# First layer of an eight-core transformer kernel: the order of ScalarE's, VectorE's and TensorE's work in its first, steady and last group

**Trace summary.** The page is one execution under the profiler, slowest core; times in us unless marked ns, Lnnn a source line. Parts: engine busy times, 40 slices in busy tenths (PEclk is TensorE's granted clock), DMA queues, the critical chain, the costliest instruction groups (busy, mean ns, idle before and its releaser), DMA issues.

```text
span 548.4 us, 9632 instructions; the slowest of 8 cores (542.1 to 548.4 us)
## 1 busy us (share of the span) xinstructions
PE 507.4 (93%) x3304; PEld 429.0 (78%) x3304; DVE 419.6 (77%) x879; ACT 297.4 (54%) x803; POOL 327.0 (60%) x490
## 2 busy tenths in 40 slices
PE   7799798998999999899899899879999999999893
PEld 6588787886887888788788788767998986777672
DVE  2568867987987986986986987757978549888685
ACT  3467656655755755655755665641212348887420
POOL 0659998998965954972941950894965849211010
PEclk8789898999999999999999999979999998999998
DMA  7265132313221120320220220133031313000001
GB/s 149 95 153 172 59 102 74 112 59 108 85 96 37 62 96 1 96 69 30 76 78 1 78 78 0 48 107 97 2 124 50 112 64 114 4 1 4 1 0 38
DMA packets 13007, 37.45 MB, mean 68 GB/s; under 512 B 1824, under 2 KB 2080, under 8 KB 12832
## 3 DMA queue, kind: packets, MB, share of 16 engines
q1 hardware_dynamic: 12960, 36.85, 21.8%
HBM read 36.32 MB, written 0.52 MB: 67 GB/s over the span
## 4 chain that ended last, share of the span: by engine, by line
PE 71%; DVE 15%; ACT 8%; issue 3%; DMA 2%; SPq 0%; DVEq 0%; ACTq 0%
PE bank L522 19%; PE bank L524 18%; PE bank L523 18%; PE bank L891 4%; PE bank L877 3%; ACT work L1080 3%; PE bank L917 2%; DMA stage<-in_w_q 2%; PE bank L676 2%; ACT pT_hl L1080 2%; DVE work L1427 1%; DVE work L1426 1%; DVE q_hl L1399 1%; ACT q_hl L1080 1%; DVE work L1424 1%
## 5 line engine op out<-in xcount | busy, mean ns | idle before, releaser
L428 POOL CAST wq_h<-stage 128x256 fp32r<-128x256 f32 x92 | 48.9, 532 | 82.9 <-PE bank L524 72.3
L1080 ACT ACTIVATE work<-bank 64x512 f32<-64x512 f32 (+3 forms) x105 | 60.7, 579 | 48.1 <-PE bank L524 38.7
L430 POOL TENSOR_TENSOR wo_l<-stage,wo_h 128x256 fp32r<-128x256 f32 x96 | 78.6, 818 | 7.7
L430 POOL TENSOR_TENSOR wq_l<-stage,wq_h 128x256 fp32r<-128x256 f32 x92 | 76.6, 833 | 7.4
L522 PE MATMUL bank<-xT_h,wq_h 128*128 128x512 f32 (+1 forms) x200 | 73.8, 369 | 0.8 <-DVE wq_l L1399 0.8
L524 PE MATMUL bank<-xT_h,wq_l 128*128 128x512 f32 (+1 forms) x200 | 71.9, 359 | 0.0
L523 PE MATMUL bank<-xT_l,wq_h 128*128 128x512 f32 (+1 forms) x200 | 71.9, 359 | 0.0
L522 PE MATMUL bank<-wo_h,aT_h 128*128 128x512 f32 x152 | 61.5, 404 | 0.4 <-DVE aT_l L1399 0.4
L428 POOL CAST wo_h<-stage 128x256 fp32r<-128x256 f32 x96 | 57.1, 595 | 6.9 <-PE bank L524 6.9
L523 PE MATMUL bank<-wo_l,aT_h 128*128 128x512 f32 x152 | 60.1, 395 | 0.0
L524 PE MATMUL bank<-wo_h,aT_l 128*128 128x512 f32 x152 | 60.0, 395 | 0.0
(11 more groups left out here) (165 smaller groups left out, 1429.1 us busy)
## 6 DMA issues: line engine op xcount, KB each, us to landing
stage<-in_w_o SPq DMA_DIRECT2D x16, 512.0 KB, 3.5
stage<-in_w_q SPq DMA_DIRECT2D x14, 512.0 KB, 3.6
stage<-in_w_kv SPq DMA_DIRECT2D x16, 256.0 KB, 2.7
stage<-in_w_down SPq DMA_DIRECT2D x4, 512.0 KB, 3.5
probs<-in_xT SPq DMA_DIRECT2D x4, 256.0 KB, 6.5
stage<-in_w_q SPq DMA_DIRECT2D x4, 256.0 KB, 8.9
xn<-in_x SPq DMA_DIRECT2D x1, 1024.0 KB, 9.2
stage<-in_w_up0a SPq DMA_DIRECT2D x2, 512.0 KB, 4.9
```

Of the source, the lines that this page charges most:

```text
L428: nc.gpsimd.tensor_copy(w_h[key][:, piece], raw).then_inc(s_high, 1)
L430: last = nc.gpsimd.tensor_tensor(w_l[key][:, piece], raw, word(w_h[key][:, piece]), ALU.subtract)
L1080: return nc.scalar.activation(dst, src, ACT.Copy)
```

**Timings so far.**

- time, median of 3 runs: 549.07 us (548.58 to 550.55)
- profiled execution: its time, its span on the slowest core: 550.37 us, 548.4 us
- spans of the eight cores: 542.1 to 548.4 us
- busy share of the span: TensorE, VectorE, ScalarE, GpSimd: 93%, 77%, 54%, 60%
- chain that ended last: TensorE 71%, VectorE 15%, ScalarE 8%, issue 3%, DMA 2%
- steps 0 to 8 of the first layer: about 0 to 380 us of the span

**Task.**

```python
q = _rope((x @ wq).reshape(B, S, 32, 128), pos)
k = _rope((x @ wk).reshape(B, S, 8, 128), pos)
v = (x @ wv).reshape(B, S, 8, 128)
qg = q.reshape(B, S, 8, 4, 128)
scores = jnp.einsum('bqhgd,bshd->bhgqs', qg, k) * sm_scale
allowed = (j <= i) & (j > i - 128)
attn = softmax(where(allowed, scores, neg), axis=-1)
out = jnp.einsum('bhgqs,bshd->bqhgd', attn, v).reshape(B, S, 4096)
x = _layernorm(x + out @ wo)
...
```

**Modification.** Only the order of work within the engines' streams changes; one small bias operation moves from step 0 to step 2. In step 0 (`not back`), TensorE does `scores(2)` ahead of `k(1)`, and ScalarE and VectorE are ordered anew. In the steps after it ScalarE does `pT_high(n, 0)` ahead of `swap(n, 4)` and `aT_high(n, 0)` ahead of `exps(3)`, and VectorE does `accumulate(1)` ahead of `pT_low(n, 0)`, `merge(3)` ahead of `accumulate(3)` and `pT_low(n, 1)` ahead of `pT_mask(n, 2)`. In the last step (`not front`), TensorE does `wo_chunk(0)`, the first part of the output projection, ahead of `pv(n1, 1)`.

```diff
--- before.py
+++ after.py
@@ -743,9 +743,9 @@
                     q(0, 3)
                     v(0)
                     transposes(0, 0)
+                    scores(2)
                     k(1)
                     v_transposes()
-                    scores(2)
                     q(1, 0)
                     transposes(0, 1)
                     scores(3)
@@ -755,13 +755,13 @@
                     return
                 if front and n > 1:
                     k(n)
-                pv(n1, 1)
-                if front and n > 1:
-                    q(n, 0)
                 if not front:
                     wo_chunk(0)
                     for t in HALF_TILES[1]:
                         wo_last(t, (0,))
+                pv(n1, 1)
+                if front and n > 1:
+                    q(n, 0)
                 transposes(n1, 3)
                 pv(n1, 2)
                 if front:
@@ -1155,34 +1155,35 @@
                     first_queries_high(1)
                     swap(0, 1)
                     high(0, 0)
+                    high(0, 1)
                     swap(0, 2)
-                    high(0, 1)
                     high(0, 2)
                     exps(0)
                     swap(0, 3)
                     exps(1)
-                    swap(0, 4)
                     scale_probs(0, 0)
                     high(0, 3)
+                    swap(0, 4)
                     v_copy()
                     pT_high(0, 0)
                     scale_probs(0, 1)
+                    exps(2)
                     v_high()
                     high(0, 4)
-                    exps(2)
                     swap(1, 0)
                     pT_high(0, 1)
                     scale_probs(0, 2)
+                    swap(1, 1)
                     exps(3)
                     aT_high(0, 0)
                     high(1, 0)
                     pT_high(0, 2)
+                    scale_probs(0, 3)
                     return
-                if n == 1:
-                    swap(1, 1)
                 if front and n > 1:
                     swap(n, 0)
-                scale_probs(n1, 3)
+                if 1 < n < GROUPS:
+                    scale_probs(n1, 3)
                 aT_high(n1, 1)
                 if front:
                     if n > 1:
@@ -1203,16 +1204,18 @@
                 scale_probs(n, 0)
                 high(n, 3)
                 exps(1)
+                pT_high(n, 0)
                 swap(n, 4)
-                pT_high(n, 0)
+                scale_probs(n, 1)
                 v_high()
-                scale_probs(n, 1)
                 exps(2)
                 high(n, 4)
                 scale_probs(n, 2)
                 pT_high(n, 1)
+                aT_high(n, 0)
                 exps(3)
-                aT_high(n, 0)
+                if n == LAST:
+                    scale_probs(n, 3)
                 pT_high(n, 2)
 
             def ffn_tanh(f, m):
@@ -1508,42 +1511,31 @@
                     merge(1)
                     invert_sums(0, 0)
                     rotate(0, 3)
-                    rotate(0, 4)
                     invert_sums(0, 1)
                     rot_low(0, 3)
                     pT_mask(0, 0)
                     merge(2)
+                    rotate(0, 4)
                     v_low()
                     rot_low(0, 4)
+                    invert_sums(0, 2)
                     pT_low(0, 0)
                     pT_mask(0, 1)
+                    merge(3)
                     rotate(1, 0)
-                    invert_sums(0, 2)
-                    merge(3)
                     pT_low(0, 1)
+                    invert_sums(0, 3)
                     pT_mask(0, 2)
                     aT_low(0, 0)
                     rot_low(1, 0)
-                    invert_sums(0, 3)
                     pT_low(0, 2)
                     return
-                if n > 1:
-                    invert_sums(n1, 3)
-                    aT_low(n1, 0)
+                if not front:
                     pT_low(n1, 2)
-                    if front:
-                        rotate(n, 0)
-                aT_low(n1, 1)
-                if front and n > 1:
-                    rot_low(n, 0)
-                pT_mask(n1, 3)
-                if front:
-                    rotate(n, 1)
-                pT_low(n1, 3)
-                if front:
-                    rot_low(n, 1)
-                aT_low(n1, 2)
-                if not front:
+                    pT_mask(n1, 3)
+                    aT_low(n1, 1)
+                    pT_low(n1, 3)
+                    aT_low(n1, 2)
                     aT_low(n1, 3)
                     accumulate(0)
                     accumulate(1)
@@ -1552,6 +1544,19 @@
                     accumulate(2)
                     accumulate(3)
                     return
+                if n > 1:
+                    invert_sums(n1, 3)
+                    aT_low(n1, 0)
+                    pT_low(n1, 2)
+                    rotate(n, 0)
+                aT_low(n1, 1)
+                if n > 1:
+                    rot_low(n, 0)
+                pT_mask(n1, 3)
+                rotate(n, 1)
+                pT_low(n1, 3)
+                rot_low(n, 1)
+                aT_low(n1, 2)
                 rotate(n, 2)
                 merge(0)
                 aT_low(n1, 3)
@@ -1562,20 +1567,24 @@
                 accumulate(0)
                 pT_mask(n, 0)
                 rot_low(n, 3)
-                pT_low(n, 0)
                 invert_sums(n, 1)
                 accumulate(1)
+                pT_low(n, 0)
                 merge(2)
+                rotate(n, 4)
                 v_low()
-                rotate(n, 4)
+                rot_low(n, 4)
                 invert_sums(n, 2)
-                rot_low(n, 4)
                 accumulate(2)
                 pT_mask(n, 1)
+                merge(3)
                 accumulate(3)
-                merge(3)
+                if n == LAST:
+                    aT_low(n, 0)
+                pT_low(n, 1)
+                if n == LAST:
+                    invert_sums(n, 3)
                 pT_mask(n, 2)
-                pT_low(n, 1)
 
             def ln_tile_stats(k, t):
 
@@ -1772,7 +1781,7 @@
             dve.wait_ge(s_rope, 16 * N_ROPE)
             for n in range(GROUPS + 1):
                 l0_step(n)
-                if n == 0:
+                if n == 2:
                     dve.wait_ge(s_const, 16 * N_CONST)
                     nc.vector.tensor_scalar(hb12_t[:, :], b12_t[:, :], 0.5, None, ALU.mult).then_inc(s_hb, 1)
             transpose_x(0)
```

**Forecast.** TensorE was taken to bound the first layer, with only its idle time and reduced clock to win. The terms 11 + 2.5 + 1 + 3 = 17.5 us came off 549.1, giving 531.6 us, range 525.5 to 540.0.

**Outcome.** Run time went down by 4.1%.

| | before | after |
|---|---|---|
| time, median | 549.42 us (548.58 to 550.55) | 527.04 us (525.82 to 527.19) |
| ratio, 95% interval | 1 | 0.9589 (0.9574 to 0.9603) |
| profiled execution: its time, its span on the slowest core | 550.37 us, 548.4 us | 527.16 us, 525.2 us |
| spans of the eight cores | 542.1 to 548.4 us | 521.6 to 525.2 us |

The kernel is 22.4 us faster. On the page of after the busy times of VectorE and ScalarE are the old ones within 1.4 us, and TensorE's matmul rows are 8.8 us shorter in sum.

A forecast was written before the change was run, and what follows sets the result against it.

The forecast's parts named there:

- over 2 us sooner: Steps 1 to 7: with pT_high(0) ahead of the swap, rot_low(4) ends over 2 us sooner and both TensorE waits should close.
- I count 11 of the 13.2 us: Steps 1 to 7: TensorE's waits for queries (10.2 us) and scaled probabilities (3.0 us); 11 us of them counted as won.
- the clock of 0.95 behind step 0: After step 0's wait the clock averages 0.95 over 50 us, 2.5 us lost; 1 us counted as won.
- 2.5 us of wait and 1 of clock: Step 0: moving the fourth head's scaling and late reciprocal wins 2.5 us of TensorE's 3.0 us wait; clock afterwards 1 us.
- wo_chunk(0) fills the wait: Last step: wo_chunk(0) fills pv(1)'s 2.7 us wait for pT_low(1); 1.5 us of idle and 1.5 us of clock counted.
- The way to slower: exps(3) behind aT_high(0) makes seven groups each 1 us late while old waits stay: 556 us; chance of slower 0.02.

**Why the prediction was right in direction and main mechanism, and where its terms were off.**

The prediction forecast 531.6 us (525.5 to 540.0) and a faster kernel. Measured were 527.04 us, 22.4 us less than before where 17.5 were forecast. The time fell inside the range, but the largest term was too small, and the terms of the first and the last group named causes that the runs don't bear out.

**Main cause.** In the seven steady groups ScalarE no longer waits for the fourth query projection (`swap(n, 4)`) with the copy of head 0's transposed probabilities (`pT_high(n, 0)`) standing behind it. That exchange of two neighbours on ScalarE, made alone in the old kernel, took 16.3 of the 22.4 us: 532.99 us, with the period of a group (the time from the value transposes of one step to those of the next) down from 43.40 to 41.16 us, where the changed kernel has 40.93 us. With it alone put back in the changed kernel the period rose to 42.05 us and the time to 536.45 us. VectorE's new order of the steady steps, made alone in the old kernel, also gave 42.05 us and 538.68 us: it shortens the same path, so the two don't add up. The prediction named the pair and its path: ScalarE idle, VectorE idle behind it, the query's low part late, TensorE waiting. The path was right: the low part starts 6.46 us after the value transposes instead of 9.13, which is the "over 2 us sooner" of the prediction.

**The step that failed: the size of the steady gain, "I count 11 of the 13.2 us".** The steady groups gave 7 x 2.47 = 17.3 us. The 13.2 us were summed from the waits of TensorE's matmul rows (1.40 + 0.39 = 1.79 us in step 7) and then discounted. The weight-load rows (PEld) of the kernel before show more idle time ahead of the same two places:

```profile
348.25 0.42 PEld L676 LDWEIGHTS bank<-ident_t,probs 128*128 128x128 f32 x4 [0.81 <-ACT probs L1136]
353.07 0.19 PEld L522 LDWEIGHTS bank<-k_hl,q_hl 128*128 128x128 f32 x1 [1.82 <-DVE q_hl L1399]
```

Together they are 2.63 us, close to the 2.47 us by which the period fell. A matmul row lasts 0.39 us although the next one starts 0.23 us after it, so the end of the last row covers part of the idle time. The Trainium skill, "Perfetto Trace Analysis", section "Identifying the Most-Contended Engine", says that the busy share of matmuls is not a good measure of how close a kernel is to its roofline, since they are pipelined, and points to the busy share of the weight loads. This case shows the like for idle time: from before to after the span of the profiled core fell by 23.2 us, the idle time between weight loads by 21.4 us (119.4 to 98.0), and that between matmul rows by 14.4 us (41.0 to 26.6). The discount from 13.2 to 11 had no ground either: every one of the 14 waits closed.

**A part of the clock was put down to the wrong wait.** The prediction took the clock of 0.95 behind step 0 for a loss by step 0's wait. On that core the larger part of it was a second fall to half, at 92.71 us, behind the wait of the last scores in step 1. Such falls in step 1 or 2 are on five of eight cores before and on no core of the seven other kernels, whichever edits they have. With them gone six periods shrank by 16.1 us where 6 x 2.47 are 14.8 us.

**Step 0: forecast 2.5 us of wait and 1 of clock.** With the order of step 0 put back alone the changed kernel took 529.97 us, 2.9 us more. That is near the forecast 3.5 us, but only 1.9 us of it arise by step 1 (medians over the cores), and the rest fits the clock of the last step, which nothing here ties to step 0. The prediction held that moving the scaling of the fourth head from behind `swap(1, 1)` closes most of TensorE's wait for it. The wait only fell from 3.0 to 2.2 us on the slowest core (to 1.7 or 1.8 us on six others, which wait up to 1.1 us more for other inputs near there), since the scaling still stands behind three copies on ScalarE and starts 2 us after its reciprocal is ready. A first fall of the clock, near 55 us, is on all eight cores before and on five after; as it is on all eight again in the kernel with the last group put back, whose step 0 is the new one, this isn't settled.

**Last group: "wo_chunk(0) fills the wait", 1.5 us of idle and 1.5 of clock.** This mechanism was wrong. With only the first part of the output projection put back behind the product of head 1's probabilities and values (`pv(1)`), TensorE waits 2.21 us there, where the changed kernel waits 1.82 us for the last exponentials, ahead of the projection. With all edits of the last group alone put back the time was 527.16 us, the same as the changed kernel. The stretch from the value transposes of step 7 to the layer norm did fall, from 34.88 to 29.94 us (medians over the cores), but by other means. 2.47 us are the two steady waits that lie in it. About 1.0 us is idle time (33.39 us on the one core of before whose clock stayed full, less 2.47 and 29.94), and with the last group put back it stays won: VectorE's steady order has `pT_low(1)` ahead of `pT_mask(2)`, and the wait ahead of `pv(1)` was 2.65 us before, 1.50 us with VectorE's steady order alone, and 1.07 us with all edits but the last group's. The remaining 1.5 us is the clock: it fell to half in the last step on seven of eight cores before and on two of eight after. That 1.0 and 1.5 us come near the 3 us counted is luck.

**The way to slower** that the prediction named had the exponentials of the fourth head, held behind `aT_high(0)`, make each group 1 us later. `aT_high(0)` does stand ahead of them, and in the last group TensorE waits 1.82 us for them; but in the steady groups TensorE has the next key and query projections to do first, and no wait of it is listed from 100 to 330 us. No run moves `aT_high(0)` alone. In the two kernels with a period of 42.05 us it stands once ahead of the exponentials and once behind them, so at that period it made no difference.

**What to carry to other kernels.**

In a pipeline where every engine runs its own stream in order, look for an engine that idles in front of an instruction whose input is late, while the next one in its stream is ready and on the path. Here exchanging two neighbours on an engine that was busy only 54% of the time gave 16 of 22 us, because TensorE, which bounds the time, waited at the end of the chain that began there. Size a stall of TensorE by the weight-load rows or, better, by the period between two equal points, not by the wait listed on the matmul rows. Look at the clock of every core, and in short stretches: an average of 0.95 over 50 us hid a fall that went and one that grew. Test each part of a re-ordering by itself: two of these edits closed the same wait, and those of the last group cancelled out.

**What the runs showed of the hardware.**

A short wait can cost more than its length, since the granted clock sometimes falls to the 1.2 GHz level with it. In every kernel the falls in the last step began during the longest wait listed there or within 2 us of its end. On cores whose clock stayed full the stretch from the value transposes of step 7 to the layer norm took 29.9 us in the changed kernel, on the two others 31.7 us; before it was 33.39 us on one core, 34.6 to 34.9 us on five and 36.1 us on two.

How many cores are hit in the last step differs from kernel to kernel. These are the waits over 0.8 us that come ahead of them or with them, and the cores hit:

| kernel | waits, us | cores of eight |
|---|---|---|
| before | 1.40 and 2.65 | 7 |
| before with ScalarE's pair exchanged | 2.36 | 6 |
| before with VectorE's steady order | 0.86 and 1.50 | 1 |
| changed | 1.82 | 2 |
| changed, with step 0 put back | 1.82 | 5 |
| changed, with ScalarE's pair put back | 0.85 and 1.82 | 7 |
| changed, with the projection put back | 2.21 | 4 |
| changed, with the last group put back | 1.07 | 0 |

On the whole more idle time goes with more falls, but two kernels with the same last group have two and five cores hit. One profiled execution of each kernel doesn't settle what decides on a single core. The Trainium skill, "TensorE: Matmul & The Clock Gate", Part 1, describes the clock as halved unless the engine has been busy. The traces agree in that the falls come with waits, and that from 100 to 325 us, where the changed kernel lists none, the clock of all eight cores stayed at its full level.
